# One table for the order of all jobs: an eight-core transformer block, attention, feed-forward and RWKV in one kernel

## The diff under test

`make_order` with its rules is replaced by a table that names each job in order; `place` runs over it as before. The 877 jobs are the same, their instructions, shapes and buffers too; only the order on each engine differs, and with it which of the shared PSUM banks a result gets. `swapped_product` gets the two waits that so far only `raw_product` had, since a `swapped_mul` may now come ahead of its `raw_mul`.

```diff
-def make_order():
-
-    at = {n: [] for n in range(NSTEP)}
...
+JOB_TABLE = """
+ln:pro0 turn:pro0 ln_apply:pro0 kv_mean:0 turned:pro0 kv:0 raw:0 kv_scale:0 raw_mul:0 swapped_mul:0 flag_rows qT:0 swapped:0 qT_copy:0 kvT:0 raw:1
...
+"""
 def make_order():
 
+
+    def job(text):
+        kind, *at = text.split(":")
+        return (kind, *(int(a) if a.isdigit() else a for a in at))
+
+    return [job(text) for text in JOB_TABLE.split()]
...
             def swapped_product(u):
                 cols = slice(u // MOVED * H, (u // MOVED + 1) * H)
+                if u % MOVED == 0:
+                    dve.wait_ge(table_in[u // MOVED], 16)
                 ps = full(dve, "swapped", u)
+                slot_free(dve, u)
```

More of the change, by code:

```diff
@@ L89 @@
 NTERMS = 3
[L90 to L103, removed]
@@ L106, in jobs_of @@
[L106 to L123, removed]
@@ new lines @@
+stacked:4:0 high:9 stacked:4:1 raw:6 restack:4:2 restack:4:3 swapped_mul:9 raw_mul:6 stacked:4:2 piece:4 kvT:1 restack:5:0 swapped:6 stacked:4:3
+swapped_mul:6 stacked:5:0 fill:9 piece:5 kvT_copy:1 low:9 restack:5:1 stacked:5:1 stacked:5:2 v:1 piece:6 restack:5:2 piece:7 restack:5:3 stacked:5:3
+low:6 join:0 swapped_mul:10 swapped:10 raw:10 high:6 piece:8 v_copy:1 maximum:0 high:10 raw_mul:10 piece:9 restack:6:0 piece:10 raw:7 swapped:7
+restack:6:1 raw_mul:7 restack:6:2 stacked:6:0 stacked:6:1 low:10 high:7 swapped_mul:7 stacked:6:2 restack:6:3 raw:11 high:11 piece:11 swapped:11
@@ new lines @@
+raw_mul:11 swapped_mul:11 fill:10 piece:12 raw:12 stacked:6:3 stacked:7:0 swapped:12 low:7 split:0 restack:7:0 low:11 raw_mul:12 fill:11 stacked:7:1
+piece:13 swapped_mul:12 restack:7:1 restack:7:2 stacked:7:2 piece:14 restack:7:3 stacked:7:3 piece:15 join:1 pairs piece:16 piece:17 maximum:1
+piece:18 step:0 setup piece:19 piece:20 content:1:1 piece:21 split:1 step:1 piece:22 step:2 piece:23 raw:13 content_low:1:1 raw_mul:13
+content_high:1:1 swapped:13 low:12 content:1:0 high:12 join:2 piece:24 piece:25 fill:12 split:2 maximum:2 values:0 content_high:1:0 piece:26 piece:27
@@ new lines @@
+step:3 content_low:1:0 piece:28 step:4 piece:29 step:5 piece:30 piece:31 join:3 swapped_mul:13 acc:0 step:6 values:1 high:13 piece:32 piece:33 step:7
+out:0 maximum:3 normalise:0 piece:34 piece:35 values:2 piece:36 step:8 piece:37 fill:13 values:3 split:3 step:9 piece:38 piece:39 swapped:14 raw:14
+low:13 swapped_mul:14 out:1 join:4 normalise:1 piece:40 piece:41 acc:1 raw_mul:14 step:10 piece:42 step:11 piece:43 piece:44 maximum:4 step:12
+piece:45 high:14 values:4 acc:2 split:4 piece:46 piece:47 values:5 step:13 join:5 piece:48 piece:49 maximum:5 step:14 out:2 step:15 piece:50 values:6
@@ new lines @@
+acc:3 normalise:2 split:5 values:7 step:16 piece:51 piece:52 raw:15 piece:53 step:17 raw_mul:15 swapped:15 step:18 piece:54 out:3 step:19 piece:55
+step:20 normalise:3 join:6 values:8 piece:56 low:14 step:21 fill:14 swapped_mul:15 values:9 piece:57 heads_copy:0 step:22 heads:0 step:23 piece:58
+piece:59 fill:15 values:10 piece:60 split:6 step:24 values:11 maximum:6 step:25 piece:61 piece:62 acc:4 project:0 step:26 project_add:0 out:4
+normalise:4 values:12 high:15 step:27 piece:63 step:28 low:15 join:7 piece:64 step:29 values:13 step:30 piece:65 step:31 piece:66 step:32 piece:67
```

160 lines of the change are left out of this document (41 added, 119 removed).

## The computation

```python
x = x + attention(_layernorm(x))   # 16 heads, causal
x = x + ffn(_layernorm(x))         # ternary weights, exact gelu, 128 -> 512 -> 128
x = x + rwkv(_layernorm(x))        # a scan over time of exp(k) and exp(k)*v, gated
x = x + ffn(_layernorm(x))         # the same weights again
```

## The kernel as it stood

| what | value |
|---|---|
| median of 2 runs | 351.61 us (350.92 to 352.3) |
| profiled execution | 351.62 us |
| its span, slowest core (core 7) | 349.6 us |
| spans of the 8 cores | 340.2 to 349.6 us |
| mean granted TensorE clock, core 7 | 0.888 |

### Its profile

How to read it: one execution, slowest core, us unless ns; L and a number is a source line. 1 busy time by engine, 2 the same in 40 slices (tenths; PEclk the granted TensorE clock), 3 DMA queues, 4 the chain that set the end, 5 groups by cost and what they waited for, 6 DMA issues and landing times. The chain is left out here.

```text
span 349.6 us, 4960 instructions; the slowest of 8 cores (340.2 to 349.6 us)
## 1 busy us (share of the span) xinstructions
PE 296.0 (85%) x1684; PEld 177.7 (51%) x1684; DVE 201.4 (58%) x605; ACT 148.7 (43%) x291; POOL 82.9 (24%) x108
## 2 busy tenths in 40 slices
PE   0869997978995969998899899888899989959747
PEld 0425453534363534765566556555566556526535
DVE  3237466676464574676787782877693866121540
ACT  2123353333232023555455555435367556843611
POOL 5222162443070422550307810100000002000310
PEclk9995799898576595899999999999899999987976
DMA  7933544465273280994100000000000000000000
GB/s 168 178 39 70 74 74 56 69 91 85 29 107 32 46 92 1 129 121 65 61 4 0 4 1 2 0 1 2 2 3 0 3 0 3 2 1 0 0 18 15
DMA packets 6633, 14.37 MB, mean 41 GB/s; under 512 B 1706, under 2 KB 2602, under 8 KB 6602
## 3 DMA queue, kind: packets, MB, share of 16 engines
q0 software_dynamic: 3344, 8.43, 17.9%
q1 hardware_dynamic: 2688, 4.40, 7.4%
q10 hardware_dynamic: 576, 1.23, 1.2%
HBM read 4.22 MB, written 0.26 MB: 13 GB/s over the span
## 5 line engine op out<-in xcount | busy, mean ns | idle before, releaser
L880 ACT ACTIVATE probs<-b_ps 128x512 f32<-128x512 f32 (+1 forms) x160 | 86.4, 555 | 119.2 <-PE b_ps L666 65.6
L637 PE MATMUL a_ps<-k,q 121*128 121x512 f32 (+2 forms) x192 | 79.4, 445 | 11.0 <-DVE mx L1061 8.1
L1058 DVE CUSTOM_DVE_ANT_0 a_ps<-a_ps,future_strip 128x128 f32<-128x128 f32 (+3 forms) x128 | 62.3, 499 | 39.1 <-PE a_ps L637 37.8
L661 PE MATMUL b_ps<-q,k 123*128 123x256 f32 x320 | 74.1, 320 | 7.9 <-DMA q<-m_parts 7.4
L661 PEld LDWEIGHTS b_ps<-q,k 123*128 123x128 f32 x320 | 56.9, 203 | 23.9 <-issue 9.1
L637 PEld LDWEIGHTS a_ps<-k,q 121*128 121x128 f32 x192 | 37.3, 206 | 47.8 <-DVE mx L1061 20.3
L1061 DVE TENSOR_REDUCE mx<-a_ps 128x1 f32<-128x512 f32 x64 | 44.0, 688 | 23.5 <-PE a_ps L637 22.6
L685 PE MATMUL acc<-probs,v_all 128*32 128x256 f32 (+1 forms) x640 | 49.9, 386 | 0.0
L1216 POOL TENSOR_TENSOR rstd<-var_eps,half_neg 128x2 f32<-128x2 f32 (+1 forms) x10 | 8.3, 830 | 116.5 <-DVE var_eps L984 116.5
L1226 POOL TENSOR_TENSOR rope_f<-rope_f 128x512 f32<-128x512 f32 x14 | 17.8, 1273 | 73.8 <-DVE rope_f L1034 73.8
L666 PE MATMUL b_ps<-future_rows,ident_b 128*128 128x256 bf16 x64 | 19.9, 310 | 0.0
(11 more groups left out here) (202 smaller groups left out, 381.4 us busy)
## 6 DMA issues: line engine op xcount, KB each, us to landing
q<-rope POOLq DMA_DIRECT2D x12, 256.0 KB, 5.9
k<-rope POOLq DMA_DIRECT2D x6, 256.0 KB, 6.2
k<-probs POOLq DMA_DIRECT2D x6, 256.0 KB, 5.7
table<-rope_table SPq DMA_DIRECT2D x2, 512.0 KB, 11.4
w_early<-early ACTq DMA_DIRECT2D x1, 832.0 KB, 9.9
q<-cont SPq DMA_DIRECT2D x12, 64.0 KB
k<-cont SPq DMA_DIRECT2D x12, 64.0 KB
q<-cont POOLq DMA_DIRECT2D x12, 64.0 KB, 7.7
```

The lines of the kernel that those rows point to most:

```text
L637: nc.tensor.matmul(a_ps[n % A_RING][:, 0:wide], q_stack[i // HB][0:FLAG_ROW + 1, HG * g + h, i % HB * P:(i % HB + 1) * P], k_stack[kh][0:F ...
L661: ins = nc.tensor.matmul(ps[:, hh * Q:(hh + 1) * Q], k_stack[j // HB][0:NROW, h, j % HB * P:(j % HB + 1) * P], q_stack[c * Q // H][0:NROW, ...
L880: nc.scalar.activation(dst, src, ACT.Exp, scale=SCALE).then_inc(probs_ready, 1)
L1058: ins = nc.vector.tensor_tensor_reduce(ps, ps, future_strip[:, H - width:H], 1.0, NEVER, ALU.add, ALU.max, accum_out=dst)
```

## Forecast, written ahead of the run

TensorE (PE) was taken as the bound, busy 296.0 of 349.6 us, partly at a lowered clock. Terms -9.5 + 0 - 2.5 - 2 - 1 + 1 = -14.0 took 351.6 to 337.6 us, range 328 to 349.

## Timing with the edit

Change in run time: -3.0%.

The changed kernel takes 339.31 us, median of 11 runs (337.96 to 344.33), beside 350.8 for 10 runs of the kernel before: a ratio of 0.9702, with a 95% interval of 0.9663 to 0.9741. It is 3.0% faster; 337.6 was forecast, 1.7 us less. The profiled execution took 338.83 us.

A forecast was written before the change was run, and what follows sets the result against it.

The forecast's parts named there:

- Step 16 (stage 4): Step 16 runs earlier as fill 13 stands directly behind its unit: -9.5 us with step 8's gain included, ends 2.5 and 10.5.
- Step 8 (stage 2): PE's m_parts wait at step 8 goes whole, with split:2 ahead of the content part and fill 12 earlier: -4.3 us.
- PE from step 8 to step 16: Without the gap at step 8 the clock stays up, so 11.0 us at clock 0.50 become 5.5.
- Behind step 16: Slow stretch from 131 to 142 us left as it is: 0; if it goes, 5.2 us come back.
- the clock stays up: Rival: the slow stretch following step 16 is regained as well, giving 332.4 us; chance 0.15.
- Between 50 and 80 us: Three PE waits, together 4.1 us, go or shrink through reordering: taken at -2.5 us, ends 0 and 4.1.
- The start: Moving flag_rows behind unit 0's sum frees DMA engines for x, so restack comes earlier: -2 us, up to 8.8 at stake.
- From 150 us on: Reordered steps, values and pieces cut PE's 8.1 us of waits for row maxima: -1 us, ends -8.1 and +3.
- The sums behind the fills: Sums wait on POOL for nine DMA issues, delaying ACT's high parts: +1 for units 14 and 15, 1 for unit 13.
- The third rival: Slower: ACT and PE held up at high:13 to high:15 behind late sums; 357.6 us, deciding from 14 us on; chance 0.10.
- The collision: Rival: fill 12 still holds m_parts at step 8 and the clock falls as before; 346.6 us, chance 0.20.
- the signs named: Profile checks: step 8 wait under 1 us, step 16 about 15.5 us behind PE reaching step 8, restack not past 26.8.

The follow-up runs named there:

- the fastest kernel: Changed kernel with fills 10 and 11 held until stage 0's m_parts landed, 13 to 15 until those of stages 5 to 7, behind later sums: 327.82 us, 0.9333.
- the last hold: Fills made to wait until small m_parts transfers have landed: 327.82 us on the changed kernel; 336.89 us on the kernel before with flag_rows late, fill 12 early.
- four moved jobs: Kernel before with only fills 12 to 14 ahead of the next unit's sum and flag_rows behind unit 0's sum, all on GpSimd: 339.15 us, 0.9676.
- held by step: Changed kernel with fills 13 to 15 held until steps 16, 24 and 32 are computed, sums of units 14 and 15 ahead of them: 335.1 us, 0.9574.
- held until landed: Changed kernel with fills 10 and 11 waiting for stage 0's m_parts to land, 13 to 15 for those of stages 5 to 7, behind later sums: 327.82 us.
- fills early, before, the first experiment: Kernel before with only the fills of units 12 to 14 moved ahead of the next unit's sum on GpSimd: 343.52 us, 0.9742.

## Looking back

### Why the prediction was right, and where not

**The sum.** Forecast -14.0, measured -12.8 between the two profiled executions (351.62 and 338.83), -11.5 between the medians. Size and direction stand. The terms of -9.5 (step 16, with step 8 in it) and -2 (the start) are real: the experiments that do them alone give 2.6% and 1.2%, 9 and 4 us. The rest nets to about nothing. That the total fits within 1.7 us is in part luck: the start gave about twice its term, the term of -2.5 was eaten by waits that the forecast did not have, and one more such wait stands at step 32.

*Step 16 (stage 4), taken at -9.5.* Right as a whole. The gain from step 0 to step 16 is 10.3 us on the slowest cores, 8.9 on core 4. It came as worked out: fill 13 directly behind its unit, and 11.95 us from there to the step. PE took 16.0 us from step 8 to step 16, where 15.5 was forecast from the point at which it gets to step 8. The wait left was forecast at 1.7 and is 2.6, since PE got from step 8 to step 16 in 13.4 us (13.8 forecast) and the fill began 4.1 us behind step 8 (3.6 forecast).

*Step 8 (stage 2).* The wait went, but not by the cause named first. The swap of `split:2` and `content_low:1:0` gives nothing that can be measured (0.9639 without it); the fill begun earlier clears the way by itself, and the part of this step that was wrong is the weight on the order of the two on VectorE.

*PE from step 8 to step 16.* Right: without the gap the clock stayed at 1.00 on all eight cores and the slow 11 us did not come. The other direction holds on most cores only: behind the wait at step 16 the clock of core 1 fell to 0.57, and that of core 3 stayed at 1.00 behind 2.68 us.

*Behind step 16, taken at 0.* The slow stretch stayed, as forecast, and "the clock stays up" did not happen. But the term misses a wait that is new: step 32 waits 2.90 us. That is about the 2.7 us that are given back between steps 16 and 32. Six us at 0.54 follow.

*Between 50 and 80 us, taken at -2.5.* Failed. The three waits named did go, but 1.2 us for `m_parts` L977, 2.0 us for ACT and 0.2 for DVE took their place. And step 0 got a wait of 3.57 us for its own `m_parts`, since fill 10 is issued 1.2 us ahead of them and fill 11 0.9 us behind their first issue. The stretch at 0.53 that follows (80 to 97 us) is not the price of this wait, as it stood there before without one (84 to 101 at 0.50). On core 4 PE is 3.1 us earlier at step 0, and all of it goes into the wait. The step that failed is the reading of the change: only the places where a collision stood before were looked at for one after, not every stage.

*The start, taken at -2.* The direction was right, the size too small. `restack` is 2.7 us earlier, and the clock of slices 4 and 5 came back. The picks land in 4.0 us, not in 8.1 (3.2 to 6.1 on the eight cores), which the forecast had as its good case. The move alone is worth 4 us on the kernel before.

*From 150 us on, taken at -1.* The waits for maxima fell from 8.6 to 3.8 us, and those for probs rose from 0.4 to 1.8: 3.4 us less in all. No time came of it, as the way from step 32 to the end is 196.2 us in both kernels; against it stand the six us at 0.54 behind step 32, which cost 2.8 us by an estimate (at 1.00 the same work would take 3.2).

*The sums behind the fills, +1 (and 1 inside the -9.5).* Not seen: PE's waits for ACT are 1.1 us in all from 95 to 160 us, and with the high parts out of the way still 1.0. The third rival is ruled out for this kernel: the delay from which it would decide was never reached.

**The rivals.** The collision did not stay at step 8 (0.20 was given); it stayed at steps 16, 0 and 32, so the rival was right about the mechanism and named too few places. Of the signs named, the mean clock of core 7 above 0.92 did not come (0.903; 0.909 on core 1); the slow stretches behind steps 0, 16 and 32 stand against it. No wait at step 8, the fill within 1 us of its low part, the clock of 1.00 up to step 16 and the two named waits gone did come; step 16 was half a microsecond off. `restack` came later than 26.8 us, a sign of being wrong, on one core (26.85 on core 6).

**What stays open.** TensorE stays at 0.53 for 17 us behind step 0. The kernel before has this stretch on all eight cores, with no wait at step 0 and, on core 7, no gap above 0.6 us between 75 and 84 us; on core 2 of the fastest kernel, whose step 0 waits for nothing, the clock is at 0.50 from 68 to 90 us. So the wait of step 0 does not make this stretch, and what does was not tried. It is the largest piece of slow clock that is left. The gain of the last hold comes from fewer waits and from full clock together; which share each has was not separated.

### What to carry to other kernels

When a few KB gate the busiest engine and bulk transfers use the same DMA engines, list for every such small transfer, over the whole program, which bulk is issued in the ten us around it: moving the bulk off one of them often puts it onto the next. Let the bulk wait for the landing of the small one, not for a step count, and look whether two bulk transfers let go together meet the next small one. And try the two or three moves that the profile names alone before believing that a whole reordering does the work: here four moved jobs gave as much as the whole table.

### What the runs showed of the hardware

How long a 4 KB transfer takes among the fills depends on how far behind the fill's first DMA it is issued. From the issue of the fill to the step that waits, in us, with the offset of the small transfer behind the fill:

| kernel, stage | offset | fill to step | own time |
|---|---|---|---|
| before, stage 2 (core 7) | 3.0 | 11.9 | 8.9 |
| changed, stage 0 (core 1; fill 11 issued at 69.93) | 1.2 | 10.9 | 9.7 |
| changed, stage 4 (core 1) | 5.6 | 11.95 | 6.35 |
| changed, stage 6 (core 1; a second fill at 135.63) | 4.0 | 12.8 | 8.8 |
| held by step, stage 6 (core 2) | 0.7 | 8.5 | 7.8 |
| held until landed, stage 7 (core 2) | 3.9 | 11.6 | 7.7 |
| fills early, before, stage 4 (core 2) | 4.3 | 11.7 | 7.35 |
| held until landed, stage 1 (core 7; fills 10 and 11 both ahead) | 5.4 | 14.9 | 9.4 |
| held until landed, stage 5 (core 2), no fill ahead | none | none | at most 2.95 |

With one fill of nine DMAs alone in flight, a transfer that is issued 3 us and more behind its start lands 11.4 to 12.0 us behind that start, and one issued 0.7 us behind it 8.5 us: what is queued before it counts for most. With six DMAs of 256 KB ahead it is 14.9 us. Where a second fill follows within its flight (stage 6 of the changed kernel) it lands 12.8 us behind the first, so what comes behind is perhaps not free either. The forecast's 11.9 us held only where the offset was 3 us or more and one fill alone was in flight. The Trainium skill (DMA: Bandwidth & Descriptors, section Queues, rings and completion order) has each DMA engine take turns between queues packet by packet. Taken by itself this would let the 4 KB past the fill's backlog; the rows disagree, with 6.35 to 9.7 us in place of the 2.95 at most that it takes with no fill ahead.

TensorE's clock did not follow the length of a gap alone. In the changed kernel it stood at about 0.5 behind each of the three steps that had waited 2.6 to 3.6 us on core 1, and already once before, behind the gap of 1.18 us at 69 us (0.50 from 70 to 72, 0.94 from 72 to 74). It did not fall behind the gap of 1.6 us at 52 us (1.00 from 50 to 67), nor behind step 8 of the first experiment, which had waited 0.85 us (1.00 from 101 to 115 on core 2). It did not fall either behind two waits at step 16 as long as those that it fell behind on other cores: 2.68 us on core 3 of the changed kernel (1.00 from 115 to 126) and 2.28 us on core 2 of the first experiment (1.00 from 117 to 128). And on core 7 of the kernel before it fell with no gap above 0.6 us since 75 us: 1.00 from 76 to 84, then 0.50 to 101. What tells these cases apart was not tried. What the fall costs can be read: from step 16 to step 32 core 3 of the changed kernel takes 20.9 us and core 1 takes 24.9.
